# Where the expert weights are split into halves: per attention batch, or after attention

**Profiler page.** How to read it: one execution, slowest core, us unless ns; L and a number is a source line. 1 busy time by engine, 2 the same in 40 slices (tenths; PEclk the granted TensorE clock), 3 DMA queues, 4 the chain that set the end, 5 groups by cost and what they waited for, 6 DMA issues and landing times. The chain is left out here.

```text
span 1041.1 us, 46773 instructions
## 1 busy us (share of the span) xinstructions
PE 973.7 (94%) x13512; PEld 802.2 (77%) x13512; DVE 878.4 (84%) x3979; ACT 835.5 (80%) x2520; POOL 723.2 (69%) x1087
## 2 busy tenths in 40 slices
PE   5989999999999999999999999983599999999995
PEld 4778888888888888888888888872366766766664
DVE  5899999999999999999999999994865565666553
ACT  5888999999999999999999999981477667577561
POOL 6676777777777777777777777762177767677673
PEclk9999999999999999999999999985699999999998
DMA  3999888998889998989889889992222322221212
GB/s 114 166 149 170 167 173 162 173 171 170 167 167 172 172 172 163 173 168 172 169 167 172 168 169 170 173 156 51 51 42 45 60 72 50 60 71 31 62 40 71
DMA packets 457484, 135.15 MB, mean 130 GB/s; under 512 B 434400, under 2 KB 450784, under 8 KB 457440
## 3 DMA queue, kind: packets, MB, share of 16 engines
q1 hardware_dynamic: 456576, 132.44, 66.8%
q10 hardware_dynamic: 864, 2.16, 0.6%
HBM read 16.58 MB, written 4.19 MB: 20 GB/s over the span
## 5 line engine op out<-in xcount | busy, mean ns | idle before, releaser
L446 ACT ACTIVATE probs<-neg,negmax 128x120 f32<-128x120 f32 x1024 | 320.3, 387 | 49.8 <-DVE negmax L475 49.4
L475 DVE CUSTOM_DVE_ANT_0 neg<-bk_s,bias_sb 128x120 f32<-128x120 f32 x1024 | 225.3, 273 | 5.9 <-PE bk_s L607 3.3
L299 POOL CAST parts<-probs 128x480 f16<-128x480 f32 x256 | 151.9, 593 | 96.1 <-ACT probs L446 96.1
L1196 POOL TENSOR_TENSOR hid<-hid_f,hid 128x512 f16<-128x512 f32 x128 | 167.0, 1310 | 65.8 <-ACT hid L1150 65.2
L307 POOL TENSOR_TENSOR parts<-o_sb,parts 128x256 f16<-128x256 f32 x256 | 172.1, 672 | 50.7 <-ACT parts L411 50.3
L607 PE MATMUL bk_s<-qk 64*128 64x120 f32 x2048 | 182.3, 296 | 6.4 <-issue 4.6
L559 DVE TENSOR_TENSOR parts<-probs,parts 128x480 f16<-128x480 f32 x256 | 170.8, 667 | 0.0
L1252 DVE TENSOR_TENSOR hid_f<-bk_u,silu 128x512 f32<-128x512 f32 x128 | 88.4, 690 | 83.7 <-POOL hid L1196 39.8
L607 PEld LDWEIGHTS bk_s<-qk 64*128 64x128 f32 x2048 | 135.7, 187 | 28.5 <-issue 8.6
L403 ACT COPY qk<-bk_a 128x496 f32<-128x496 f32 x256 | 146.6, 573 | 3.0 <-PE bk_a L594 3.0
L650 PE MATMUL bk_o<-v_hi,w_f 120*128 120x65 f16 x1024 | 121.7, 196 | 1.6 <-DMA w_f<-parts 1.6
(11 more groups left out here) (167 smaller groups left out, 3452.7 us busy)
## 6 DMA issues: line engine op xcount, KB each, us to landing
y_all<-y SPq DMA_DIRECT2D x128, 64.0 KB, 2.0
wst<-ffn_w SPq DMA_DIRECT2D x64, 96.0 KB, 2.5
w_f<-parts SPq DMA_TRANSPOSE x260, 3.7
x_sb<-x SPq DMA_DIRECT2D x64, 64.0 KB, 2.3
out<-x_sb SPq DMA_DIRECT2D x16, 256.0 KB, 2.2
ctx_f<-ctx_t SPq DMA_DIRECT2D x64, 60.0 KB, 2.4
w_f<-wqkv_t ACTq DMA_DIRECT2D x3, 512.0 KB, 5.4
wp_sb<-wp_t ACTq DMA_DIRECT2D x1, 512.0 KB, 6.2
```

What stands on the lines that cost most here:

```text
L299: pool.tensor_copy(p_parts[g][:, 0, :, 0:K], probs[g % 2][:, :, :]).then_inc(p_hi_ready, 1)
L446: e = nc.scalar.activation(probs[g % 2][:, i, :], neg[g % 2][:, i, :], ACT.Exp, bias=negmax[g % 2][:, i:i + 1], scale=-1.0)
L475: r = nc.vector.tensor_tensor_reduce(out=neg[g % 2][:, i, :], in0=bk_s[i % 2][:, (i // 2) * K:(i // 2 + 1) * K], in1=bias_sb[:, :], scale= ...
L1196: nc.gpsimd.tensor_tensor(hid[1][par][:, ic, :], hid_f[ic % 2][:, :], hid[0][par][:, ic, :], ALU.subtract).then_inc(hid_lo_ready, 1)
```

**Starting point.**

| what | value |
| --- | --- |
| time, median of 3 | 1042.19 us |
| time, lowest and highest | 1038.77 to 1042.43 us |
| span of the profiled execution | 1041.1 us |
| mean granted TensorE clock in it | 0.973 |
| busy: TensorE, VectorE, ScalarE, GpSimd | 973.7, 878.4, 835.5, 723.2 us |
| attention, routing, experts (about) | to 722 us, to 747 us, to the end |

**Task.**

```python
# x: [64, 128, 128], context: [64, 120, 128], 16 heads of 64, E = 8 experts, I = 512
x = x + xattn(layernorm(x), context, context, bias, Wq, Wk, Wv, Wp)
x2 = layernorm(x)
affinity = softmax(einsum('bsd,ed->bse', x2, gate_w)).transpose(0, 2, 1)
gating, idx = top_k(affinity, 32)                 # 32 of 128 tokens, per batch element and expert
x_in = x2[bidx, idx]
h = silu(einsum('bekd,eid->beki', x_in, w_gate)) * einsum('bekd,eid->beki', x_in, w_up)
x_e = einsum('beki,edi->bekd', h, w_down)
x = x + zeros_like(x2).at[bidx, idx].add(gating[..., None] * x_e)
```

**Change tried.** The 128x192 pieces leave the slots of attention. Expert 0's weights (gate, up and down, 128x512 each) are loaded and split in three slots of the drain. The other seven experts' 21 chunks of 128x512 are loaded into four staging tiles, which lie in the part of the gathered tokens' source that round 0 has finished with, and are split in round 0, three in each step, for the expert of the next step. TensorE waits for them ahead of that expert's first projection.

```diff
-    WCH = ffn_w.shape[1] // B
+    WCH = I
+    CHUNKS = 3
...
+        def chunk(t):
+            return t - B if isinstance(t, int) and B <= t < B + CHUNKS else None
...
-            def load_ffn(b, par):
-                if some(b):
-                    sp.wait_ge(loaded_ffn, 16 * b)
-                if some(b - 1):
-                    sp.wait_ge(ffnw_ready, b - 1)
-                alone(sp)
-                src = ffn_w[:, bass.ds(b * WCH, WCH)] if not isinstance(b, int) else ffn_w[:, b * WCH:(b + 1) * WCH]
-                sp.dma_start(wst[par][:, :], src).then_inc(loaded_ffn, 16)
+            def load_ffn(i):
+                if some(i - 1):
+                    sp.wait_ge(ffnw_ready, i - 1)
+                    alone(sp)
+                sp.dma_start(wst[i % 2][:, :], ffn_w[:, i * E * I:i * E * I + WCH]).then_inc(loaded_ffn, 16)
...
-                    if g == 1 and live(t + 1):
-                        load_ffn(t + 1, (par + 1) % 2)
+                    if g == 1 and chunk(t + 1) is not None:
+                        load_ffn(chunk(t + 1))
...
-                if g == 1 and live(t):
-                    at = slice(t * WCH, (t + 1) * WCH) if isinstance(t, int) else bass.ds(t * WCH, WCH)
-                    act.wait_ge(loaded_ffn, (t + 1) * 16)
-                    alone(act)
-                    nc.scalar.activation(ffn_hi[:, at], wst[par][:, :], ACT.Copy, scale=WSCALE).then_inc(ffn_hi_ready, 1)
+                if g == 1 and chunk(t) is not None:
+                    i = chunk(t)
+                    act.wait_ge(loaded_ffn, (i + 1) * 16)
+                    nc.scalar.activation(ffn_hi[:, i * E * I:i * E * I + WCH], wst[i % 2][:, :], ACT.Copy,
+                                         scale=WSCALE).then_inc(ffn_hi_ready, 1)
...
-                if g == 2 and live(t):
-                    at = slice(t * WCH, (t + 1) * WCH) if isinstance(t, int) else bass.ds(t * WCH, WCH)
-                    dve.wait_ge(ffn_hi_ready, t + 1)
-                    alone(dve)
-                    nc.vector.scalar_tensor_tensor(out=ffn_lo[:, at], in0=wst[par][:, :], scalar=WSCALE, in1=ffn_hi[:, at],
+                if g == 2 and chunk(t) is not None:
+                    i = chunk(t)
+                    at = slice(i * E * I, i * E * I + WCH)
+                    dve.wait_ge(ffn_hi_ready, i + 1)
+                    nc.vector.scalar_tensor_tensor(out=ffn_lo[:, at], in0=wst[i % 2][:, :], scalar=WSCALE, in1=ffn_hi[:, at],
                                                    op0=ALU.mult, op1=ALU.subtract).then_inc(ffnw_ready, 1)
...
+        half_xg = B // 8 * D
+        staged = [a[:, 0:B // 4, :].rearrange("p a b -> p (a b)")[:, i * half_xg:(i + 1) * half_xg].bitcast(F32)
+                  for a in (xg_hi, xg_lo) for i in range(2)]
+        LATER = CHUNKS * (E - 1)
...
+        def weight_columns(k):
+            e, part = 1 + k // CHUNKS, k % CHUNKS
+            return slice(part * E * I + e * I, part * E * I + (e + 1) * I)
...
+            def load_weights(k):
+                if k >= len(staged):
+                    sp.wait_ge(staged_ready, k - len(staged) + 1)
+                else:
+                    sp.wait_ge(gather_written, 4 * M)
+                sp.nop(nofuse=True)
+                sp.dma_start(staged[k % len(staged)], ffn_w[:, weight_columns(k)]).then_inc(
+                    staged_loaded[k % len(staged)], 16)
...
             turn(1, 0)
+            for k in range(len(staged)):
+                load_weights(k)
             for r in range(R):
                 for e in range(E):
+                    if r == 0:
+                        for k in range(len(staged) + CHUNKS * e, min(LATER, len(staged) + CHUNKS * (e + 1))):
+                            load_weights(k)
...
                 k = IC * n + ic
+                if ic == 0 and isinstance(n, int) and 0 < n < E:
+                    pe.wait_ge(staged_ready, CHUNKS * n)
...
+            def weights_hi(k):
+                act.wait_ge(staged_loaded[k % len(staged)], 16 * (k // len(staged) + 1))
+                nc.scalar.activation(ffn_hi[:, weight_columns(k)], staged[k % len(staged)], ACT.Copy,
+                                     scale=WSCALE).then_inc(staged_hi_ready, 1)
...
                 hid_hi(n, 1, odd)
                 hid_hi(n, 2, odd)
+                if isinstance(n, int) and n < E - 1:
+                    for k in range(CHUNKS * n, CHUNKS * (n + 1)):
+                        weights_hi(k)
...
+            def weights_lo(k):
+                dve.wait_ge(staged_hi_ready, k + 1)
+                nc.vector.scalar_tensor_tensor(out=ffn_lo[:, weight_columns(k)], in0=staged[k % len(staged)], scalar=WSCALE,
+                                               in1=ffn_hi[:, weight_columns(k)], op0=ALU.mult,
+                                               op1=ALU.subtract).then_inc(staged_ready, 1)
...
                 hidden(n, 2)
                 if early:
                     later_take(dve, 3 * n + 1)
+                weights = isinstance(n, int) and n < E - 1
+                if weights:
+                    weights_lo(CHUNKS * n)
+                    weights_lo(CHUNKS * n + 1)
...
                 if with_scatter:
                     add(r - 1, 0, bk_q[0])
+                if weights:
+                    weights_lo(CHUNKS * n + 2)
                 hidden(n, 3)
```

More of the change, by code:

```diff
@@ L77, in attention @@
     S, B, D, K, HD, H, DH, E = (v[n] for n in ("S", "B", "D", "K", "HD", "H", "DH", "E"))
-    PAIRS, GROUPS, GH, GP, WCH, SCORE, QK, OW = (v[n] for n in (
-        "PAIRS", "GROUPS", "GH", "GP", "WCH", "SCORE", "QK", "OW"))
+    PAIRS, GROUPS, GH, GP, WCH, SCORE, QK, OW, I, CHUNKS = (v[n] for n in (
+        "PAIRS", "GROUPS", "GH", "GP", "WCH", "SCORE", "QK", "OW", "I", "CHUNKS"))
     x_sb, xg_hi, xg_lo, ffn_hi, ffn_lo, logits, ident, ident_h, iota, gate_sb = (v[n] for n in (
@@ L854, in experts @@
         "x_sb", "xg_hi", "xg_lo", "ffn_hi", "ffn_lo", "ident_h", "iota", "pick", "gain", "out", "sem"))
+    ffn_w, WCH, CHUNKS = (v[n] for n in ("ffn_w", "WCH", "CHUNKS"))
     R = B // 16
@@ L904, in experts @@
         pick_ready = sem("pick_ready")
+        half_xg = B // 8 * D
+        staged = [a[:, 0:B // 4, :].rearrange("p a b -> p (a b)")[:, i * half_xg:(i + 1) * half_xg].bitcast(F32)
+                  for a in (xg_hi, xg_lo) for i in range(2)]
+        LATER = CHUNKS * (E - 1)
+        staged_loaded = [sem(f"staged_loaded{i}") for i in range(len(staged))]
+        staged_hi_ready, staged_ready = sem("staged_hi_ready"), sem("staged_ready")
+        def weight_columns(k):
+            e, part = 1 + k // CHUNKS, k % CHUNKS
+            return slice(part * E * I + e * I, part * E * I + (e + 1) * I)
         def some(count):
```

**Estimate beforehand.** The prediction took TensorE's issue to bound attention's slot. Attention -4, filling -1, drain +1 and round 0 +5 summed to +1, so 1043 us, range 1032 to 1051; faster 0.29, within 0.5% 0.44, slower 0.27.

**Effect.** Change in run time: +0.97%.

The changed kernel takes 1050.28 us (median of 4, 1047.30 to 1051.60) against 1041.03 us before: a ratio of 1.0097, 95% interval 1.0076 to 1.0117, so 9.3 us slower. The profiled execution after is the fastest of its four (1047.3 us, span 1045.5), so the two profiles differ by 4.4 us, less than the medians.

What follows compares the result with a forecast made beforehand.

Steps and rivals of the forecast that it cites:

- 3 to 5 us for round 0: Expert round 0: casts and subtractions ahead of the fourth silu and product cost +5 at most, +3 to +5 likely.
- about 2 us of waiting after step 0: Round 0: expert 1 can't start before its weights are split, so TensorE waits about 2 us.
- 0.5 us in each of six later steps: Round 0, steps after step 0: an estimated 0.5 us of TensorE waiting in each of six.
- strongest way to a slower time: Round 0: late fourth chunk delays GpSimd's halves and down projection, 1.5 us a step, no gain in attention: 1054 us.
- the wait for the weights of the next expert: Round 0: TensorE can't start the next expert until its split ends; about 2 us after step 0, 0.5 in six later steps.
- the slot as TensorE's own issue: Attention: TensorE's issue sets the 10.47 us slot, so removing VectorE's 0.27 us returns only what engine coupling leaves.
- 4 us for attention: Attention's 64 slots: removing the pieces gains an estimated 0.07 us a slot, or 4 us.
- 1 us more gained in filling: Filling the pipeline: perhaps 1 us more gained.
- 1 us lost in draining: Drain: expert 0's three wide chunks return about 1 us of cost.
- the other reading: Attention: VectorE sets the slot, 64 x 0.27 = 17 us gained, less 5, about 1030 us; no separate chance given.

Runs made afterwards that it cites:

- loads alone: Changed kernel with the 21 chunks loaded into staging tiles but neither cast nor subtracted, all experts reading expert 0's halves, no TensorE wait: 1037.48 us.
- subtractions alone: Changed kernel with the 21 chunks loaded and subtracted by VectorE, ScalarE's casts left out, all experts reading expert 0's halves: 1045.50 us.
- casts alone: Changed kernel with the 21 chunks loaded and cast by ScalarE, VectorE's subtractions left out, all experts reading expert 0's halves: 1047.31 us.
- split two steps ahead: Changed kernel with experts 0 and 1 split in the drain and step n of round 0 splitting expert n+2, nothing left out: 1051.24 us.

**Why the prediction was wrong.**

**The main cause.** In round 0 of the expert stage TensorE has no room: in the kernel before it is busy for 61.8 us of the 62.1 from VectorE's first product of gate and up to the seventh gating of y. The change puts three casts a step into ScalarE's program and three subtractions into VectorE's, ahead of the fourth silu, the gating and the fourth product. They delay the work that empties TensorE's banks and that makes its next weights ready; TensorE then waits, and has no idle time in which to make that up. The stretch grows to 73.7 us with TensorE busy for 62.4 and its granted clock at 1.00 as before. With the chunks neither loaded nor split the kernel took 1036.4 us and the stretch 62.1; loads alone brought it to 1037.5, subtractions alone to 1045.5, casts alone to 1047.3, all of it to 1050.3. So the work in round 0 costs 13.9 us by the medians (11.6 by the traces of the stretch), either engine's share is enough for most of that, and attention gives back 4.3.

**The term that failed.** The prediction forecast a balance, 1 us slower, and allowed 3 to 5 us for round 0: about 2 us of waiting after step 0, 0.5 us in each of six later steps, since two microseconds a step fit on either engine on average. Measured, the stretch from VectorE's first product to the first gating grew by 4.1 us (11.8 to 15.9; TensorE's wait for the weights after step 0 is 3.1), the next five steps, from gating to gating, by 1.3 to 1.9 each, and the last not at all. The average idle time was there and no use: in the kernel before, VectorE's idle time in this stretch is 12.6 us of waits for TensorE, 8.6 for GpSimd and 3.2 for ScalarE, and ScalarE's 8.2 us for VectorE and 7.4 for TensorE, and their own work is what the next one waits for. The prediction's strongest way to a slower time had the size (a late fourth chunk, 1.5 us a step) but put no gain in attention beside it, and so came to 1054. Its path, through GpSimd's halves and the down projection, isn't where TensorE waited: its waits name the split weights and, without that wait, ScalarE's copies. That the measured 1050.3 us lies just under the upper end of the range, 1051, owes nothing to the sum.

**The wait that looked like the cause wasn't.** The prediction also named the wait for the weights of the next expert, and the trace after shows it, 11.1 us in seven waits. With that wait taken away (round 0 reading expert 0's weights) the kernel took 1050.5 us, and with the split a step earlier 1051.2. With the wait away, TensorE waited 8.5 us for ScalarE's copies of gathered tokens and 2.3 us for silus and products instead. A wait in the list is where a delay is met last; here others of nearly the same total, 10.8 us, stood behind it.

**Attention: about the right size, by luck.** The prediction read the slot as TensorE's own issue and allowed 4 us for attention, from an estimate of 0.07 us a slot, with 1 us more gained in filling and 1 us lost in draining. The loop over slots gained 5.5 us in the trace (0.10 a slot; 3.7 to 5.3 in eight other traces with the same loop), and all of attention with its ends 4.3 us by the medians. But when, in the kernel without the chunks, a third of TensorE's query and key matmuls was left out as well, 57 slots took 604.1 us, and 603.4 with them in, while TensorE waited 14.6 us for VectorE: TensorE does not set that slot. That it didn't set the slot before either, when VectorE had more to do, is inferred. Nor did VectorE's 0.27 us a slot all come back, which would have been the 17 us of the other reading: only 0.10 did, and part of the rest shows in VectorE's own rows, where the subtraction of the probabilities grew from a mean of 667 to 700 ns, four of them a slot (0.13 us). The section on the hardware shows how. The stretch with the drain took 2.3 us longer in this trace, where the prediction had 1 us, and 0.2 to 3.1 us longer in the seven traces with the same drain, this one among them, so that term isn't settled.

**What stays open.** With the split two steps ahead, putting the subtractions behind the fourth product made the kernel slower still, 1060.9 us, part of it by a granted clock of 0.92 in round 0; spreading them over the step left it at 1051.4. No place without cost was found, and with the work spread casts also waited up to 1.84 us for their loads. Late loads have a share that wasn't separated: with the casts alone 4.6 us of waits for loads stand in a round that grew by 9.3, in the changed kernel 3.2 us in one that grew by 11.6. Whether earlier loads would make the work fit wasn't tried.

**What to carry to other kernels.**

Before work is moved into a stretch, look at which engine is full there and what refills it: here, where TensorE was busy for 61.8 of 62.1 us, whatever delayed the emptying of its banks came out as time, and the idle share of the other engines was not room. When a trace names a wait, take that wait away before believing it; here the time stayed within 0.3 us, and leaving out the loads and splits brought 13.9. And a saved instruction on a busy engine needn't bring its own length (here 0.10 of 0.27 us): test which engine sets the pace by cutting another's work, since nearly equal busy times (217.7 and 219.5 of 220 us) don't tell.

**What the runs showed of the hardware that was not expected.**

VectorE's subtraction of the probabilities, which reads two tensors in SBUF, starts in attention beside GpSimd's subtraction `xg_lo`. In the kernel before (timeline, GpSimd and VectorE) GpSimd's runs from 404.07 to 404.50, and VectorE's takes 0.64 us:

```profile
404.07 0.43 POOL L355 TENSOR_TENSOR xg_lo<-xn,xg_hi 128x128 f32 x1
...
404.48 0.64 DVE L559 TENSOR_TENSOR parts<-probs,parts 128x480 f16<-128x480 f32 x1
```

After, in a slot without the weight chunk, the subtraction starts inside GpSimd's (670.71 to 671.14):

```profile
670.71 0.43 POOL L357 TENSOR_TENSOR xg_lo<-xn,xg_hi 128x128 f32 x1
670.85 0.80 DVE L561 TENSOR_TENSOR parts<-probs,parts 128x480 f16<-128x480 f32 x1
```

It takes 0.80 us, 0.16 more, with 671.14 - 670.85 = 0.29 us of it under GpSimd's instruction. This is one of the four subtractions of a slot, and it accounts for the growth of their mean: from 100 to 600 us it started 0.02 us before GpSimd's end and took 0.634 us in the kernel before (mean of 44), and 0.25 us before that end and 0.770 us after (mean of 47). Where the overlap is longer, the duration is longer by as much (0.74 us at 0.22, 0.80 at 0.28): as if VectorE waited until about 0.12 us before GpSimd's recorded end and then ran in its usual time. The Trainium skill, "SBUF — State Buffer", section "Who interferes with whom", states that a VectorE instruction with two inputs in SBUF contends with a GpSimd instruction that reads SBUF, and section "SBUF: two separate sides" that whichever starts first gets the shared port pair for the whole instruction, while the other is blocked; these rows agree, with 0.14 us for a mean overlap of 0.25. So an instruction that started 0.24 us earlier against GpSimd's end here ended only 0.10 us earlier.
